# A graph network's second layer with 280 instead of 224 sorted columns, bodies of six groups, and its counting sort on VectorE

## What was changed

The sorted columns SC go from 224 to 280, so 126 groups are gathered and 336 tiles are formed. A body holds 6 groups and 16 tiles, in turns of 3, 3, 2, 3, 3 and 2 tiles; 30 groups are unrolled. The gathered messages have three buffers instead of four. The window of a group goes from 64 to 48 nodes and that of a tile from 128 to 144. The sort's small arithmetic moves from GpSimd to VectorE; TensorE adds 49152 to a rank in its own bucket, so that VectorE finds it by a maximum over the buckets straight from PSUM. The sort's steps are hooked into earlier steps of the first layer's loop, two steps apart instead of five. GpSimd's first gathers wait for the table and for their indices, no longer for VectorE to have unpacked the records and cleared the sums.

```diff
-SC = 224
-SH = SC // 2
+SC = 280
+NPART = 4
+SH = SC // NPART
-BODY = UG // 4
+BODY = UG // 6
+HALVES = (3, 3, 2, 3, 3, 2)
+EARLIER = (0, 3, 6, 8, 11, 14)
-WU, WT = 64, 128
+WU, WT = 48, 144
+BIGRANK = 49152.0
-HOOKED = 8
-RSTEP = 5
+HOOKED = 5
-        PEEL = 32
+        PEEL = 30
...
# GpSimd
+            L.do(nc.gpsimd.affine_select(out=TRI, in_=TRI, compare_op=ALU.not_equal, fill=BIGRANK, base=0, pattern=[[-1, P]], channel_multiplier=1))
...
-            def ranks(j):
-                w = min(NBK, 2 * j + 2) - 2 * j
-                pool.wait_ge(s_rankc, j + 1)
-                L.do(nc.gpsimd.tensor_tensor(SEV[:, 0:w, :], SEV[:, 0:w, :], BR[:, j % 2, 0:w, :], ALU.mult))
-                L.do(nc.gpsimd.tensor_tensor(RANK[:, 0:w, :], RANK[:, 0:w, :], SEV[:, 0:w, :], ALU.add))
-                pool.sem_inc(s_rankfree, 1)
-
-            for j in range(PAIRB):
-                ranks(j)
...
-            pool.sem_inc(s_slots, 1)
+            pool.wait_ge(s_slots, 1)
+            pool.wait_ge(s_frec, 4)
             for c0, c1, frec in FREC:
                 for c in range(c0, c1):
                     pool.indirect_dma_start(out=rec_table, ...)
...
                 for t in range(4):
-                    pool.indirect_dma_start(out=GM[:, k, t * D:(t + 1) * D], ...).then_inc(s_gath[k], 16)
+                    pool.indirect_dma_start(out=GM[:, k % 3, t * D:(t + 1) * D], ...).then_inc(s_gath[k % 3], 16)
# TensorE
             pe.wait_ge(s_h2c, NT)
+            pe.sem_inc(s_seg, 3)
             pe.wait_ge(s_most1, 1)
-            pe.sem_inc(s_seg, 4)
...
+            def tile_segments(k, e, begun):
+                if begun:
+                    pe.wait_ge(s_gacc, e + (2 - HALVES[(k - 1) % 6]))
+                for i in range(HALVES[k]):
+                    pe.wait_ge(s_gw, e + (i + 3))
+                    nc.tensor.matmul(psum[0:D, TSEG[k % 2], WT * i:WT * i + WT], lhsT=WG[3 * (k % 2) + i], rhs=OHD[3 * (k % 2) + i], start=True, stop=True).then_inc(s_gseg, 1)
...
# VectorE, in the first layer's loop
+            def highest(j):
+                dve.wait_ge(s_rank, j + 1)
+                found = psum[:, 2 * (j % 2):2 * (j % 2) + 2, 0:SC]
+                if j == 0:
+                    vec.tensor_copy(RANK, found).then_inc(s_max, 1)
+                else:
+                    dve.wait_ge(s_max, j)
+                    vec.tensor_tensor(RANK, RANK, found, ALU.max).then_inc(s_max, 1)
+            def places():
+                dve.wait_ge(s_max, PAIRB)
+                V.do(vec.tensor_tensor(RANK[:, 0, :], RANK[:, 0, :], RANK[:, 1, :], ALU.max))
+                vec.tensor_scalar(idx_msg[:, PADC:ST], RANK[:, 0, :], BIGRANK, None, ALU.subtract).then_inc(s_slots, 1)
...
-                if 94 <= at and (at - 94) % RSTEP == 0 and (at - 94) // RSTEP < PAIRB:
-                    j = (at - 94) // RSTEP
+                if 76 <= at and (at - 76) % 2 == 0 and (at - 76) // 2 < PAIRB:
+                    j = (at - 76) // 2
...
+                if 81 <= at and (at - 81) % 2 == 0 and (at - 81) // 2 < PAIRB:
+                    highest((at - 81) // 2)
+                if at == 131:
+                    places()
# VectorE, ahead of the second layer's loop
-            dve.wait_ge(s_tab[0], 16 * ((NT + 1) // 2))
-            dve.wait_ge(s_tab[1], 16 * (NT // 2))
             dve.wait_ge(s_scol, 1)
...
+            dve.sem_inc(s_most1, 1)
+            dve.sem_inc(s_goht, 1)
...
+            dve.wait_ge(s_tab[0], 16 * ((NT + 1) // 2))
+            dve.wait_ge(s_tab[1], 16 * (NT // 2))
             dve.wait_ge(s_srowout, 48)
             V.do(vec.memset(ACC, 0.0))
-            dve.sem_inc(s_most1, 1)
```

More of the change, by code:

```diff
@@ L239, in gnn @@
         s_rank = sem("s_rank")
-        s_rankc = sem("s_rankc")
-        s_rankfree = sem("s_rankfree")
+        s_max = sem("s_max")
+        s_rec = sem("s_rec")
+        s_frec = sem("s_frec")
         s_slots = sem("s_slots")
@@ L291, in gnn @@
         LNT = scr[:, 0:1200].rearrange("p (q f) -> p q f", f=D)
[L292 to L299, removed]
+        GM = scr[:, 0:576].rearrange("p (s c) -> p s c", s=3)
+        IDX = scr[:, 576:588].bitcast(U32).rearrange("p (s c) -> p s c", s=3)
+        OH1 = scr[:, 592:976].rearrange("p (s t c) -> p s t c", s=2, t=4)
+        RROW = scr[:, 976:1232].bitcast(BF16)
+        TB = scr[:, 1232:2000].rearrange("p (s c) -> p s c", s=4)
+        OHT1 = scr[:, 2000:2512]
+        TMP1 = scr[:, 2512:2896].rearrange("p (s c) -> p s c", s=2)
+        ACC = scr[0:D, 3280:3280 + N + WT]
         B2C = small[0:D, 63:64]
-        QODD = scr[32:33, 6200:6480].bitcast(I32)
-        OHD = idx_src[:, 0:4 * P].bitcast(F32).rearrange("p (s c) -> p s c", s=4)
-        WG = idx_src[:, 4 * P:4 * P + 4 * D].bitcast(F32).rearrange("p (s f) -> p s f", s=4)
+        slots = idx_src[:, :].bitcast(F32)
+        OHD = [slots[:, s * WT:(s + 1) * WT] for s in range(4)] + [scr[:, 2896 + s * WT:2896 + (s + 1) * WT] for s in range(2)]
+        WG = [slots[:, 4 * WT + s * D:4 * WT + (s + 1) * D] for s in range(4)] + [scr[:, 3184 + s * D:3184 + (s + 1) * D] for s in range(2)]
         USEG, TSEG = (4, 2), (5, 3)
@@ L307, in gnn @@
         TYP = idx_msg[:, 0:ST].bitcast(F32)
-        TILE1 = base_all[0:1, 4:4 + ST + 1 + UG]
+        TILE1 = base_all[0:1, 5:5 + ST + 1 + UG]
         QROW = base_all[32:33, 0:ST]
-        UNP = [scr[:, k * ST:(k + 1) * ST] for k in range(3)]
+        UNP = [scr[:, 4616 + k * ST:4616 + (k + 1) * ST] for k in range(3)]
+        QODD = UNP[0][32:33, :].bitcast(I32)
         MINT = scr[:, 4032:4160]
@@ L622, in _ @@
[L622 to L633, removed]
@@ L642, in _ @@
[L642 to L651, removed]
@@ L696, in gather @@
                 for t in range(4):
-                    pool.indirect_dma_start(out=GM[:, k, t * D:(t + 1) * D], out_offset=None, in_=msg_table,
-                                            in_offset=bass.IndirectOffsetOnAxis(ap=IDX[:, k, t:t + 1], axis=0)).then_inc(s_gath[k], 16)
-            for k in range(4):
+                    pool.indirect_dma_start(out=GM[:, k % 3, t * D:(t + 1) * D], out_offset=None, in_=msg_table,
+                                            in_offset=bass.IndirectOffsetOnAxis(ap=IDX[:, k % 3, t:t + 1], axis=0)).then_inc(s_gath[k % 3], 16)
+            for k in range(6):
                 gather(k, 0)
@@ L708, in _ @@
                 with pool.Fori(pool.snap(first, min_val=0, max_val=1), BODY) as i:
-                    g = pool.snap(p * UG + i * 4)
-                    for k in range(4):
+                    g = pool.snap(p * UG + i * 6)
+                    for k in range(6):
                         gather(k, g)
@@ L765, in totals @@
                 for e, b in enumerate(range(2 * j, min(NBK, 2 * j + 2))):
-                    for h in range(2):
+                    for h in range(NPART):
                         last = nc.tensor.matmul(psum[0:SH, 0, h * NBK + b:h * NBK + b + 1], lhsT=BR[:, j % 2, e, h * SH:(h + 1) * SH], rhs=onesh[:, 0:1], start=True, stop=True)
@@ L772, in offsets @@
                 pe.wait_ge(s_tri, 1)
-                for h in range(2):
-                    nc.tensor.matmul(psum[0:NBK, 1, 0:SC], lhsT=TOT[:, h * NBK:(h + 1) * NBK], rhs=STEPW[:, (1 - h) * SH:(3 - h) * SH], start=(h == 0), stop=(h == 1))
-                for h in range(2):
-                    last = nc.tensor.matmul(psum[0:NBK, 1, SC:SC + 1], lhsT=TOT[:, h * NBK:(h + 1) * NBK], rhs=onesh[0:SH, 0:1], start=(h == 0), stop=(h == 1))
+                for h in range(NPART):
+                    nc.tensor.matmul(psum[0:NBK, 1, 0:SC], lhsT=TOT[:, h * NBK:(h + 1) * NBK], rhs=STEPW[:, (NPART - 1 - h) * SH:(2 * NPART - 1 - h) * SH],
+                                     start=(h == 0), stop=(h == NPART - 1))
+                for h in range(NPART):
+                    last = nc.tensor.matmul(psum[0:NBK, 1, SC:SC + 1], lhsT=TOT[:, h * NBK:(h + 1) * NBK], rhs=onesh[0:SH, 0:1], start=(h == 0), stop=(h == NPART - 1))
                 last.then_inc(s_off, 1)
@@ L796, in between @@
             def between(at):
-                if 19 <= at and (at - 19) % 2 == 0 and (at - 19) // 2 < PAIRB:
-                    totals((at - 19) // 2)
-                if at == 72:
+                if 3 <= at and (at - 3) % 2 == 0 and (at - 3) // 2 < PAIRB:
+                    totals((at - 3) // 2)
+                if at == 56:
                     offsets()
-                if at == 81:
+                if at == 65:
                     starts()
-                if 96 <= at and (at - 96) % RSTEP == 0 and (at - 96) // RSTEP < PAIRB:
-                    rank((at - 96) // RSTEP)
+                if 78 <= at and (at - 78) % 2 == 0 and (at - 78) // 2 < PAIRB:
+                    rank((at - 78) // 2)
             def steps(i, h, hooked):
@@ L958, in body1 @@
                 at = (lambda v: v) if isinstance(b, int) else pe.snap
-                g, e, n, used, tused = at(b * 4), at(b * 8), at(b * 2), at(b * 64), at(b * 32)
-                for k in range(4):
```

(181 more changed lines are left out.)

150 lines of the change are left out of this document (64 added, 86 removed).

## The computation

```python
def reference(x, src, dst, edge_attr_16, edge_type_8, edge_weight1, ...):
    h = relu(layernorm(x)); x = x + L0(src, dst, h)                     # two steps of a normalised adjacency
    h = relu(layernorm(x)); x = x + L1(h, edge_weight1, ..., src, dst, edge_type_8)
    h = relu(layernorm(x)); x = x + L2(h, edge_index, ...)              # ten steps of a polynomial filter
    h = relu(layernorm(x)); x = x + L3(h, edge_index, edge_attr_16, ...)  # an MLP on every edge
    return x

def L1(inputs, norm, weight1, weight2, bias1, bias2, src, dst, rel_type):
    h1 = relu(einsum('ni,rij->nrj', inputs, weight1) + bias1)
    h2 = einsum('nrj,rjo->nro', h1, weight2)       # 8 relations per node
    msg = h2[src, rel_type] * norm
    agg = segment_sum(msg, dst, num_segments=3125)
    return relu(agg + bias2)
```

## The kernel as it stood

| quantity | value |
|---|---|
| time, median of 3 runs | 2867.99 us (2864.45 to 2873.6) |
| profiled execution, own time | 2867.34 us |
| profiled execution, span of the trace | 2865.6 us |
| TensorE matmul busy | 2278.8 us (80%) |
| VectorE busy | 1852.4 us (65%) |
| GpSimd busy | 1637.7 us (57%) |
| ScalarE busy | 977.6 us (34%) |
| second layer's indirect gathers, 560 | from 617.1 to 1354.3 us |

### Profiler output for the unedited kernel

How to read it: one execution, slowest core, us unless ns; L and a number is a source line. 1 busy time by engine, 2 the same in 40 slices (tenths; PEclk the granted TensorE clock), 3 DMA queues, 4 the chain that set the end, 5 groups by cost and what they waited for, 6 DMA issues and landing times.

```text
span 2865.6 us, 68312 instructions
## 1 busy us (share of the span) xinstructions
PE 2278.8 (80%) x18737; PEld 1572.1 (55%) x18738; DVE 1852.4 (65%) x6335; ACT 977.6 (34%) x2660; POOL 1637.7 (57%) x1717
## 2 busy tenths in 40 slices
PE   2888899866676666666699999798888888888887
PEld 2433479655564444444699999544444444444443
DVE  7999975356756666666766666655555555555555
ACT  2655770125533333333000000244444444444442
POOL 6245777636667777776000000277777777777773
PEclk9999998859966665565799999699999999999997
DMA  1000000122223333332000000233333333333322
GB/s 38 1 1 10 1 3 3 44 60 62 67 61 73 70 70 73 70 70 60 13 2 3 2 2 2 36 53 53 51 52 52 52 52 51 52 52 52 51 53 31
DMA packets 249340, 115.06 MB, mean 40 GB/s; under 512 B 154019, under 2 KB 248059, under 8 KB 249184
## 3 DMA queue, kind: packets, MB, share of 16 engines
q1 hardware_dynamic: 198768, 79.14, 11.6%
q0 software_dynamic: 50416, 33.72, 8.6%
HBM read 104.79 MB, written 7.92 MB: 39 GB/s over the span
## 4 chain that ended last, share of the span: by engine, by line
POOL 24%; PE 21%; issue 19%; DMA 3%; DVE 2%; ACT 1%; POOLq 0%; DVEq 0%; ACTq 0%
POOL adj L723 17%; PE psum L875 12%; POOL scr L697 7%; DMA scr<-msg_table,scr 2%; PE psum L870 2%; PE psum L940 1%; DMA adj<-node_table,adj 1%; PE psum L955 1%; PE psum L1059 1%; PE psum L1069 1%; PE psum L1075 1%; PE psum L1053 1%; PE psum L1062 1%; PE psum L948 1%; PE psum L1037 1%
## 5 line engine op out<-in xcount | busy, mean ns | idle before, releaser
L723 POOL DMA_INDIRECT adj<-node_table,adj x784 | 753.1, 961 | 722.7 <-issue 702.0
L697 POOL DMA_INDIRECT scr<-msg_table,scr x560 | 537.6, 960 | 224.7 <-issue 157.4
L875 PE MATMUL psum<-scr,adj 128*128 128x144 bf16 x6600 | 414.5, 226 | 0.0
L875 PEld LDWEIGHTS psum<-scr,adj 128*128 128x128 f16 x6600 | 412.9, 98 | 0.0
L1218 ACT ACTIVATE scr<-psum,side 128x48 f32<-128x48 f32 x1120 | 233.4, 317 | 142.5 <-PE psum L955 103.4
L1883 DVE CAST adj<-psum 128x192 bf16<-128x192 f32 x196 | 70.1, 358 | 314.1 <-PE psum L1075 312.2
L940 PE MATMUL psum<-scr 128*48 128x64 f32 x1120 | 127.4, 282 | 165.3 <-DMA scr<-msg_table,scr 88.9
L1453 DVE TENSOR_SCALAR scr<-iota_all,scr 128x250 f16<-128x250 f16 (+1 forms) x784 | 240.6, 371 | 0.2 <-DVE scr L1423 0.2
L1166 ACT ACTIVATE adj<-psum 128x250 f32 (+1 forms) x392 | 181.5, 487 | 132.7 <-PE psum L820 128.4
L813 PE MATMUL psum<-scr 128*128 128x250 f16 (+1 forms) x784 | 188.3, 326 | 45.4 <-DVE scr L1456 20.9
L1053 PE MATMUL psum<-ident,adj 128*64 128x128 f32 x784 | 118.6, 274 | 131.2 <-issue 65.8
(11 more groups left out here) (363 smaller groups left out, 3817.3 us busy)
## 6 DMA issues: line engine op xcount, KB each, us to landing
scr<-msg_table SPq DMA_DIRECT2D x280, 93.8 KB
adj<-rel_rows SPq DMA_DIRECT2D x196, 128.0 KB
adj<-node_table,adj POOLq DMA_INDIRECT x784
scr<-msg_table,scr POOLq DMA_INDIRECT x560
scr<-src_rows SPq DMA_DIRECT2D x70, 128.0 KB
adj<-in_edge_attr_dram SPq DMA_DIRECT2D x390, 16.0 KB
msg_table<-scr SPq DMA_DIRECT2D x25, 192.0 KB, 1.9
rec_table<-rel_b,idx_msg POOLq DMA_INDIRECT x140
```

The source lines that it names most:

```text
L697: pool.indirect_dma_start(out=GM[:, k, t * D:(t + 1) * D], out_offset=None, in_=msg_table, in_offset=bass.IndirectOffsetOnAxis(ap=IDX[:, k ...
L723: pool.indirect_dma_start(out=G3[:, k, t, 0:D], out_offset=None, in_=node_table, in_offset=bass.IndirectOffsetOnAxis(ap=IDX3[:, k, t:t + 1 ...
L875: last = nc.tensor.matmul(psum[:, 3 + (b - 1) % 5, (m - m0) * PART:(m - m0 + 1) * PART], lhsT=adj_blk[:, q, m, :], rhs=parts[:, q, :, :], ...
```

## Measured

Change in run time: +0.64%.

The changed kernel takes 2884.85 us (median of 7 runs, 2880.66 to 2895.55) where the kernel before takes 2866.02 us: a ratio of 1.0064, 95% interval 1.0049 to 1.008. It is slower by 0.64%, 73 us above the 2812 us forecast. The profiled execution spans 2880.3 us, 14.7 us more than the one before.

The account below looks back on a forecast made before the run. It took GpSimd's gathers, 5.0 us per group, to bound the second layer: 2868 - 70 (fewer groups) + 15 (slipping pace) - 5 (earlier gathers) = 2808, plus 4 for late scatters: 2812 us, range 2784 to 2858.

Parts of the forecast that it names:

- GpSimd's gathers set the pace, at 5.0 us per group: Second layer: GpSimd issues one group of four gathers in 5.0 us, while TensorE and VectorE have room.
- The pace slips by 15 us in all: Second layer, unrolled first groups and where tile work and gathers meet: a somewhat slower pace takes off 15 us.
- The rival of the prediction: Second layer: three tiles in flight, one gather buffer less, make 126 groups need 756 us; about 2890 us; slower 0.10.
- The first layer ends where it did: First layer: sort on VectorE costs at most 22 us for maxima plus 8 us; faster one-hots return 28 us.
- the gathers start 5 us earlier: Start of the second layer: gathers no longer wait for unpacking and start before 617 us, 5 us gained.
- The price of a maximum: Sort in the first layer: 25 maxima over 2x280 columns cost at most twice 0.44 us each, 22 us.
- The gain of the one-hots: First layer: VectorE's one-hots return from 0.441 to 0.340 us each, 28 us over roughly 280.
- The scatters end near 598 us: First layer: 280 scatters take 367 us, from near 230 to near 598 us, just as the message table is ready.
- Fourteen groups less are worth 70 us: Second layer: gathered groups fall from 140 to 126, which at 5.0 us each saves 70 us.
- Behind the second layer nothing changes: After the second layer: the forecast's sum has no term for this part.

## Review

### Why the prediction was wrong

The main cause of the slower time is a wait that the change made: with three tiles in a turn and two buffers for the rows that ScalarE scales and VectorE reduces, ScalarE cannot scale the third tile until VectorE has reduced the first, and VectorE does that only in its next turn. With four buffers and nothing else altered, the changed kernel went from 2884.85 to 2793.25 us, that is 92 us less and 2.5% faster than the kernel before. ScalarE's wait for VectorE's reductions fell in the loop from 247.8 of 495 us to 15.3 of 440 us.

Point by point:

- *GpSimd's gathers set the pace, at 5.0 us per group.* True of the kernel before, where 80 gathers went out in 100 us. It was carried over to the changed kernel on the argument that TensorE and VectorE have room. They had: neither is busy for more than 75 us in 100 after the change. Yet the loop takes 5.5 us per group. Room in every engine did not bound the time of a ring of waits, in which each engine waits for the next one to hand a piece on or to empty a buffer.
- *The pace slips by 15 us in all, in the unrolled first groups and where tile work and gathers meet.* This is the step that failed: the wait above was not in the sum. At the pace before (6.3 us per unrolled group, 5.0 us in the loop) 126 groups would take 669 us; they took 811 us, a slip of 142 us. Of it 94 us lie in the unrolled groups, 9.4 us each; some 15 of them pass before the first gathered group is added. There the transposes for the third layer stand in the same order on ScalarE and TensorE and have one pair of PSUM banks, so each of ScalarE's waits holds the next transposes up, and they hold the next tiles. Leaving the transposes out saved 94 us of that part with two buffers and 43 us with four; two buffers more saved 61 us there beside the transposes and 9 us without them. About 51 us of the slip stayed with four buffers: 7.4 us per unrolled group and 5.2 us in the loop. In the loop TensorE then still waits for VectorE's one-hots over source rows (75.8 of 440 us), and those for the rows' transfer; no run took that apart, nor what the missing fourth gather buffer costs.
- *The rival of the prediction, a chain through TensorE, ScalarE and VectorE at 6.0 us per group.* This was the right mechanism: the average became 811/126 = 6.4 us. Its start was assumed late, while the gathers began 37 us early, so it is in part luck that its 2890 us lie so near to the measured 2884.85 us. It could have been seen in the code: two buffers covered a turn of two tiles exactly, and the turn became three.
- *The first layer ends where it did, and the gathers start 5 us earlier.* Both were too small: VectorE's first reduction after the first layer's loop moved from 416.4 to 392.8 us, 24 us, and the first gather starts 36.6 us earlier. The 13 us between the two go with gathers that no longer wait for unpacking, but they were not kept: the first gathered group is added only 21 us earlier, at 609.1 instead of 630.3 us. Two terms were mis-sized. The price of a maximum was bounded at 0.88 us and measured 0.72. The gain of the one-hots was taken from their mean durations, 0.441 and 0.340 us, which overlap: by busy time per instruction they cost 45.0/117 = 0.385 us beside GpSimd's arithmetic and 44.8/175 = 0.256 us with GpSimd idle. All 784 went from 240.6 to 199.9 us of busy time.
- *The scatters end near 598 us.* They ended at 551 us, because the ranks were ready at 186 and not 230 us; each still took 1.3 us with its issue. The first gather did not wait for them but, for the last 13.9 us, for the table. Whether they cost time in another way was not tested; with 224 columns they ended at 471 us, and the first gather started at 575.2 instead of 580.5 us.
- *Fourteen groups less are worth 70 us.* That can be had only at the old pace. With the sort and the early start alone, at 224 sorted columns and the old loop, the kernel takes 2829.24 us; with 280 columns and four buffers it takes 2793.25 us. So the larger bodies are worth 36 us once the wait is gone, and cost 56 us as they were written (2884.85 against 2829.24 us). Of these 36 us about 13 lie behind the second layer, where no run explains them.
- *Behind the second layer nothing changes.* The sum has no term for it, and it became 17.9 us shorter in the profiled runs. No run tells why; without this luck the changed kernel's profiled run would have been some 33 us longer than the one before, not 15.

The Trainium skill ("SBUF — State Buffer", section "Who interferes with whom") says that a VectorE instruction in a two-port mode, which `tensor_scalar` can enter, and a GpSimd instruction exclude each other: the one that issues first holds the shared ports for its whole length. The same section of the Trainium skill says that a VectorE instruction with two inputs in SBUF, the engines' working memory, contends with a GpSimd instruction that reads SBUF. The trace agrees in direction: with GpSimd's arithmetic gone, the one-hot of one scalar operand went from 0.385 to 0.256 us of busy time, and the comparison of two tensors from a mean of 0.561 to 0.410 us. No run here shows in which mode the one-hots ran.

### What to carry to other kernels

Before putting more work into one turn of a software pipeline, count for every buffer how many pieces a turn fills and in which turn the reader empties them: if a turn fills more than there are buffers, the writer waits for the reader's next turn. On engines that work in order such a wait is passed on to everything queued behind it, here to transposes that had nothing to do with it, so side work beside a pipeline multiplies the price (94 us against 43). Idle shares of the engines do not show this; the list of who waits for whom does. And measure an earlier start at the first finished result, not at the first transfer: here the first gather came 37 us earlier and the first addition 21 us.

### What was not expected of the hardware

In the unrolled part TensorE's granted clock was lower in the kernel with more waits: from 700 to 760 us its mean over stretches at 2.4 and at 1.2 GHz is 0.73 of full speed in the changed kernel, 0.97 in the kernel before and 0.91 with four buffers, while TensorE is busy for 38.55, 37.12 and 39.70 of the 60 us. The tiles' first products, one link of the ring of waits, show it, from 620 to 860 us of the changed kernel, then from 620 to 800 us with four buffers:

```profile
L909 PE MATMUL psum<-scr 125*128 125x192 f32 x146 | 52.8, 494 | 11.8 <-ACT scr L1172 11.7
```

```profile
L909 PE MATMUL psum<-scr 125*128 125x192 f32 x144 | 38.9, 387 | 13.9 <-ACT scr L1172 6.9 <-ACT stat L1172 6.4 <-DMA scr<-msg_table 0.4
```

These products are busy for 14 us more at the lower clock, for nearly the same number; how much of the 61 us that four buffers saved in the unrolled part came back through the clock was not taken apart. That is no rule of waits: in the loop, from 1060 to 1160 us, the granted clock is 0.69 in the changed kernel, 0.59 in the kernel before and 0.70 with four buffers, so there the clock does not tell why four buffers are faster.

Everything behind the second layer also became 7 to 20 us shorter in the changed kernel and in all its variants (1486.7 to 1499.3 us against 1506.3 us), although the change alters no line of it. From the kernel before to the changed one the fourth layer's 784 gathers go from 961 to 955 ns each; no run tells why.
